# The first expert chunk: order of the low halves and of the weight splits

## Chip, cores and metric

The kernel runs on one core of one Trainium2 chip. The metric is the device time of one execution in microseconds. It is measured several times, and the median counts. A profiled execution gives the rows below.

## What is computed

The kernel computes a graph layer and, on its result, a mixture-of-experts layer over N = 1250 tokens of D = 512 features. The change touches only the second:

```python
def _moe(x, router_w, w_gate, w_up, w_down):        # E, K = 8, 2; hidden H = 1024
    flat = x.reshape(-1, d)
    logits = flat @ router_w.T
    topk_vals, topk_idx = jax.lax.top_k(logits, K)
    topk_w = jax.nn.softmax(topk_vals, axis=-1)
    dense_w = zeros((s, E)).at[arange(s)[:, None], topk_idx].add(topk_w)
    g = jnp.einsum('sd,edh->esh', flat, w_gate)
    u = jnp.einsum('sd,edh->esh', flat, w_up)
    y = jnp.einsum('esh,ehd->esd', jax.nn.silu(g) * u, w_down)
    return jnp.einsum('esd,se->sd', y, dense_w)
# x = x + gnn(layernorm(x), edges);  x = x + moe(layernorm(x))
```

## The kernel before

The five engines run queues of their own, written out by hand, and meet at semaphores. After the graph layer and the routing, the tokens are sorted into chunks of up to 352 rows (`CAP`), each for one expert. With these inputs there are eight chunks, one for each of the eight experts. A chunk has three row groups of 128, 128 and 96 rows (`SUBS`).

**Split numbers.** Every product of the stage is computed from high and low halves: a value is copied to fp32r (high) by ScalarE, and VectorE subtracts that from the value (low). `three` (lines 1074, 1076, 1078) then issues three products: high by high, high by low, low by high.

**Rows.** GpSimd gathers a chunk's rows by indirect DMA (`rows_of`, line 382), then the old output rows (`old_rows`, line 390). TensorE turns each row group into PSUM (`turn_rows`, line 1254; `turn`, line 1068). ScalarE writes the high half `rT_h` (`rows_high`, line 553) and VectorE the low half `rT_l` (`rows_low`, line 949). The turn of the third row group uses the first one's PSUM bank again, so it waits for the chunk's first low half.

**Weights.** An expert's weights come in six pieces of 1 MB: 0 to 3 are gate and up, 4 and 5 are down. SP loads each into one of three buffers `raw` (`load_gu`, `load_dn`, `rest`), ScalarE writes the high half (`high`, line 508), VectorE the low half (`low`, line 864). Piece q uses buffer q mod 3, and SP loads a buffer again only when VectorE has split the piece in it (semaphore `s_wl`). In the first chunk piece 0 is split before the stage begins, and the copies of pieces 0 to 3 are issued ahead of `rows_high`.

**A chunk on TensorE.** `gate_up` (line 1270) waits for the chunk's three low halves, then runs eight column groups m: 12 products for gate and 12 for up. Two groups use one piece. Group m waits until the SiLU (gate) and the product (up) of group m - 2 have freed its bank. In chunk 0 the products for the slot weights (`slot_weights`, line 1266) stand ahead of group 5. `down` (line 1286) follows, one call for each row group, with the turns of the next chunk's rows between: groups 0 and 1 turned, `down(n, 0)`, group 2 turned, `down(n, 1)`, `down(n, 2)`.

**A hidden block** m is, in order: SiLU on ScalarE (line 559), product with up on VectorE (955), high copy on ScalarE (563), low half on VectorE (958). `down(n, 0)` needs the low half of block k for its step k.

**Order in chunk 0.** VectorE: low half of rows 0, split of piece 1, low halves 1 and 2, split 2, block 0, split 3, block 1, the products `slotW` (line 1011), block 2, split 4, block 3, split 5, blocks 4 and 5, the three copies of the slot weights (lines 1021 and 1023), blocks 6 and 7. Then, if the chunk ends its expert (`flag`, `If`), the splits of pieces 0 to 2 of the next expert, and then the loop over the other chunks. In that loop the first low halves of rows come first, and the next expert's pieces 0, 1 and 2 are handled ahead of blocks 2, 4 and 6. ScalarE: high halves of the rows, blocks 0 to 7 with piece 4 behind block 0 and piece 5 behind block 1, then the flag, and pieces 0 to 2 of the next expert.

Of the kernel before, what the change touches and what calls it, by code (L numbers as in the profile page):

```python
# [19 lines left out]
def gnn_moe_program(nc, x, src, dst, edge_attr, W1, b1, W2, b2, gamma, beta,  # L20
# [7 lines left out]
    N, D = x.shape  # L28
    E = src.shape[0]
    NX, _, H = w_gate.shape  # L30
    NT = -(-N // P)
    LASTN = N - (NT - 1) * P
# [14 lines left out]
    NSUB = len(SUBS)  # L47
# [14 lines left out]
    GUC, DC = 4, 2  # L62
# [16 lines left out]
    with ExitStack() as ctx:  # L79
# [118 lines left out]
        def sems(names):  # L198
            return [sem(n) for n in names.split()]
# [19 lines left out]
        s_tab, s_hotr, s_slot, s_sloti = sems("s_tab s_hotr s_slot s_sloti")  # L219
# [14 lines left out]
        def chunk(n):  # L234

            return bass.ds(n, 1) if not isinstance(n, int) else slice(n, n + 1)

        def flag(engine, row, n):

            return engine.value_load(tile_v[0:1, row, chunk(n)], min_val=0, max_val=1)  # L240

        def expert_of(engine, n):
            return engine.value_load(tile_v[0:1, 0, chunk(n)], min_val=0, max_val=NX - 1)
# [94 lines left out]
        def _(pool):  # L338
# [39 lines left out]
            def rows_of(n):  # L378
                for i, (_, w) in enumerate(SUBS):
                    if n:  # L380
                        pool.wait_ge(s_rt, NSUB * (n - 1) + i + 1)
                    pool.indirect_dma_start(rows[0:w, i, :], None, x2_dram[:, :], column(slot_i, n, i)  # L382
                                            ).then_inc(s_rows[i], 16)

            def old_rows(n):

                if n:
                    pool.wait_ge(s_added, 16 * NSUB * n)
                for i, (_, w) in enumerate(SUBS):
                    pool.indirect_dma_start(old[0:w, i, :], None, out[:, :], column(slot_i, n, i)  # L390
                                            ).then_inc(s_old[i], 16)
# [32 lines left out]
        def _(act):  # L424
# [68 lines left out]
            for n, (lo, w) in enumerate(CHUNKS):  # L493
                for m in range(KD):
                    i = n * KD + m
# [9 lines left out]
            def high(q, e):  # L505

                act.wait_ge(s_raw[q % SRING], 32 * (e * 2 + (q // SRING + 1)))
                act.copy((gu_h + dn_h)[q][:, :], raw[:, q % SRING, :]).then_inc(s_wh, 1)  # L508
# [41 lines left out]
            def rows_high(n, i):  # L550
                a, w = SUBS[i]
                act.wait_ge(s_rt, n * NSUB + (i + 1))
                act.copy(rT_h[:, :, a:a + w], ps[:, 4 + i % 2, :].rearrange("p (k n) -> p k n", k=KD)[:, :, 0:w]
                         ).then_inc(s_rh, 1)
# [10 lines left out]
            def hidden(n, m):  # L565
                silu(n, m)
                hidden_high(n, m)

            def piece_used(n, q):
                act.wait_ge(s_gu, n * 2 * KH + 2 * MPP * (q + 1))  # L570
# [3 lines left out]
            high(3, 0)  # L574
            for i in range(NSUB):
                rows_high(0, i)
            for m in range(KH):
                hidden(0, m)
                if m < DC:
                    high(GUC + m, 0)  # L580
            act.wait_ge(s_tab, 1)
            ends = flag(act, 1, 0)
            with act.If(ends):
                e = expert_of(act, 0) + 1
                for q in range(3):
                    piece_used(0, q)
                    high(q, e)
            last = act.value_load(last_i[0:1, 0:1], min_val=SURE - 1, max_val=CHUNK - 1)
            with act.Fori(0, last) as j:
                n = within(j)  # L590
                ends, next_ends = flag(act, 1, n), flag(act, 1, n + 1)
# [6 lines left out]
                with act.If(ends):  # L598
                    e = expert_of(act, n) + 1
# [14 lines left out]
        def _(dve):  # L614
# [10 lines left out]
            def link(ins):  # L625
                fresh(ins)
                settled()
# [233 lines left out]
            def low(q, e):  # L861

                dve.wait_ge(s_wh, e * PARTW + (q + 1))
                dve.tensor_tensor((gu_l + dn_l)[q][:, :], raw[:, q % SRING, :], (gu_h + dn_h)[q][:, :].bitcast(F32),  # L864
                                  ALU.subtract).then_inc(s_wl, 1)
# [80 lines left out]
            def rows_low(n, i):  # L946
                a, w = SUBS[i]
                dve.wait_ge(s_rh, n * NSUB + (i + 1))
                dve.tensor_tensor(rT_l[:, :, a:a + w], ps[:, 4 + i % 2, :].rearrange("p (k n) -> p k n", k=KD)[:, :, 0:w],  # L949
                                  rT_h[:, :, a:a + w].bitcast(F32), ALU.subtract).then_inc(s_rl, 1)  # L950

            def hidden(n, m):
                dve.wait_ge(s_sig, n * KH + (m + 3))
                dve.wait_ge(s_gu, n * 2 * KH + (2 * m + 2))
                dve.tensor_tensor(act_m[:, m % 2, :], act_m[:, m % 2, :], ps[:, 2 + m % 2, 0:CAP], ALU.mult  # L955
                                  ).then_inc(s_hid, 1)
                dve.wait_ge(s_hh, n * KH + (m + 1))
                dve.tensor_tensor(hT2_l[:, m, :], act_m[:, m % 2, :], hT2_h[:, m, :].bitcast(F32), ALU.subtract
                                  ).then_inc(s_hl, 1)
# [39 lines left out]

            dve.sem_inc(s_hid, 2)  # L1000
            dve.sem_inc(s_hl, 2)
            rows_low(0, 0)
            low(1, 0)
            rows_low(0, 1)
            rows_low(0, 2)
            low(2, 0)
            hidden(0, 0)
            low(3, 0)
            hidden(0, 1)
            for i in range(3):  # L1010
                dve.tensor_tensor(slotW[:, :, i, :], slotE[:, :, :],
                                  w_part[:, i, :].unsqueeze(2).broadcast_to([P, 2 * NT, SLOTS]), ALU.mult
# [4 lines left out]
            low(5, 0)  # L1017
            hidden(0, 4)
            hidden(0, 5)
            dve.wait_ge(s_wslot, 1)  # L1020
            link(dve.tensor_copy(w_slot[:, :], ps[:, 6, 2 * SLOTS:3 * SLOTS]))
            for i in (1, 0):
# [1 line left out]
                                              in0=w_slot[:, :] if i else w_sum[:, :], scalar=1.0 / 2048,  # L1024
                                              in1=ps[:, 6, i * SLOTS:(i + 1) * SLOTS], op0=ALU.mult, op1=ALU.add))
            dve.sem_inc(s_ysb, 1)
            hidden(0, 6)
            hidden(0, 7)
            ends = flag(dve, 1, 0)
            with dve.If(ends):  # L1030
                e = expert_of(dve, 0) + 1
                for q in range(3):
                    low(q, e)

            last = dve.value_load(last_i[0:1, 0:1], min_val=SURE - 1, max_val=CHUNK - 1)
            with dve.Fori(0, last) as j:
                n = within(j)
                ends, next_ends = flag(dve, 1, n), flag(dve, 1, n + 1)
# [8 lines left out]
                with dve.If(ends):  # L1047
                    e = expert_of(dve, n) + 1
# [296 lines left out]
```

## Time and profile before

| what | us |
|---|---|
| runs (3): lowest, median, highest | 782.81, 785.6, 786.1 |
| the profiled execution, device time | 783.8 |
| its span | 781.8 |
| TensorE busy (share of the span) | 694.7 (89%) |
| VectorE busy | 469.0 (60%) |
| ScalarE busy | 358.8 (46%) |
| GpSimd busy | 253.3 (32%) |

The expert stage runs from about 366 us to the end. Times in the rows are microseconds from the start of the span. DVE is VectorE, ACT ScalarE, PE TensorE, POOL GpSimd, and a trailing q stands for an engine's sequencer. PEclk is the clock that TensorE was granted, as a share of 2.4 GHz. A number in brackets at the end of a timeline row is the idle time of the engine before it, and what ended it.

### The profile page before, as it was taken

The page shows a single profiled execution, that of the slowest core. Times are in us where ns is not written, and L with a number is a line of the kernel's source. Part 1 is how long each engine was busy: PE and PEld are TensorE (multiplying, and loading weights), DVE is VectorE, ACT ScalarE, POOL GpSimd, SP SyncE. Part 2 cuts the span into 40 slices and gives each one's busy share as a digit, 9 for nine tenths or more (in the row PEclk, how much of TensorE's full clock was granted, in tenths as well). Part 3 has the DMA queues.
Part 4 walks back from the last instruction along what each step waited for, and adds up shares of the span by engine and source line. Part 5 has one row for each costly group of instructions (what it writes and reads, how often), then busy time and mean ns, then how long its engine had stood idle before and what let it go on. Part 6 is the DMA issues. An engine that isn't in the chain of part 4 may idle for free.

```text
span 781.8 us, 11866 instructions
## 1 busy us (share of the span) xinstructions
PE 694.7 (89%) x3331; PEld 540.5 (69%) x3332; DVE 469.0 (60%) x801; ACT 358.8 (46%) x406; POOL 253.3 (32%) x242
## 2 busy tenths in 40 slices
PE   0567797999999899994997999999999999999994
PEld 0433343444444788692895998989989899898993
DVE  7467787887877444868756555545555455554420
ACT  2467676876775431552424452524425254252310
POOL 1577777777730000001400503315032150321301
PEclk9879899999999899985998999999999999999998
DMA  8989999999992013073736643736437364372100
GB/s 295 362 272 394 405 398 409 369 407 402 401 380 81 0 54 108 1 258 93 241 109 230 217 145 113 262 122 223 137 120 255 131 220 136 126 247 80 43 1 34
DMA packets 72591, 161.79 MB, mean 207 GB/s; under 512 B 6361, under 2 KB 39145, under 8 KB 67576
## 3 DMA queue, kind: packets, MB, share of 16 engines
q1 hardware_dynamic: 51808, 98.52, 35.3%
q0 software_dynamic: 17888, 57.63, 20.3%
q10 hardware_dynamic: 2872, 5.37, 2.0%
q8 instruction: 11, 0.18, 0.1%
q14 instruction: 12, 0.10, 0.0%
HBM read 148.63 MB, written 13.51 MB: 207 GB/s over the span
## 4 chain that ended last, share of the span: by engine, by line
PE 66%; POOL 13%; issue 6%; DVE 6%; DMA 4%; ACT 2%; DVEq 1%; ACTq 0%; POOLq 0%
PE ps L1074 19%; PE ps L1078 19%; PE ps L1076 18%; POOL xg L357 13%; PE ps L1122 6%; DMA xg<-xn_rows,srcT 3%; PE ps L1068 3%; DVE stats L642 1%; PE ps L1217 1%; DMA x_sb<-in_x_dram 1%; DVE gu_l L864 1%; DMA xn_rows<-xn 1%; DVEq L729 0%; DVE onehot L734 0%; PE ps L1249 0%
## 5 line engine op out<-in xcount | busy, mean ns | idle before, releaser
L1122 PE MATMUL ps<-ea,onehot 128*128 128x512 f32 (+1 forms) x386 | 184.8, 628 | 33.4 <-DVE onehot L734 33.1
L357 POOL DMA_INDIRECT xg<-xn_rows,srcT x157 | 150.2, 957 | 69.2 <-issue 46.6
L1074 PE MATMUL ps<-rT_h,gu_h 128*128 128x352 f32 x512 | 165.2, 323 | 1.6 <-DVE rT_l L949 1.6
L1078 PE MATMUL ps<-rT_h,gu_l 128*128 128x352 f32 x512 | 165.4, 323 | 0.0
L1076 PE MATMUL ps<-rT_l,gu_h 128*128 128x352 f32 x512 | 164.6, 321 | 0.0
L1122 PEld LDWEIGHTS ps<-ea,onehot 128*128 128x128 f32 (+1 forms) x386 | 73.4, 199 | 114.6 <-issue 102.9
L398 POOL DMA_INDIRECT out_dram<-y_sb,target x24 | 23.8, 990 | 290.4 <-DVE y_sb L966 283.4
L710 DVE TENSOR_TENSOR ea<-ea,ps 128x1024 f32<-128x1024 f32 (+1 forms) x79 | 92.2, 1207 | 24.1 <-ACT ps L461 24.1
L461 ACT COPY ps<-xg 128x1024 f32<-128x1024 f32 (+1 forms) x79 | 77.6, 1006 | 61.5 <-DMA xg<-xn_rows,srcT 38.0
L1074 PEld LDWEIGHTS ps<-rT_h,gu_h 128*128 128x128 f32 x512 | 96.1, 188 | 2.6 <-DVE rT_l L949 2.1
L1078 PEld LDWEIGHTS ps<-rT_h,gu_l 128*128 128x128 f32 x512 | 97.0, 189 | 0.0
L1076 PEld LDWEIGHTS ps<-rT_l,gu_h 128*128 128x128 f32 x512 | 96.2, 188 | 0.3
L864 DVE TENSOR_TENSOR gu_l<-raw,gu_h 128x2048 fp32r<-128x2048 f32 x32 | 73.5, 2302 | 36.2 <-ACT gu_h L508 33.8
L382 POOL DMA_INDIRECT rows<-x_rows,slot_i x24 | 40.9, 1704 | 151.7 <-DVE slot_i L940 143.7
L563 ACT CAST hT_h<-act_m 128x352 fp32r<-128x352 f32 x64 | 31.1, 487 | 117.3 <-DVE act_m L955 117.3
L1074 PE MATMUL ps<-dn_h,hT_h 128*128 128x512 f32 (+1 forms) x192 | 77.5, 404 | 0.0
L466 ACT ACTIVATE ea<-ea 128x2048 f32<-128x2048 f32 (+1 forms) x40 | 75.0, 1874 | 4.3 <-DVE ea L710 4.3
L1078 PE MATMUL ps<-dn_h,hT_l 128*128 128x512 f32 (+1 forms) x192 | 76.4, 398 | 0.0
L1076 PE MATMUL ps<-dn_l,hT_h 128*128 128x512 f32 (+1 forms) x192 | 76.1, 396 | 0.0
L508 ACT CAST gu_h<-raw 128x2048 fp32r<-128x2048 f32 x32 | 60.7, 1908 | 21.5 <-DMA raw<-in_L_ffn_w_up_dram 13.9
L508 ACT CAST dn_h<-raw 128x2048 fp32r<-128x2048 f32 x16 | 29.8, 1908 | 78.0 <-PE ps L1078 75.1
L734 DVE TENSOR_TENSOR onehot<-node,dstT 128x128 f32 (+1 forms) x193 | 47.4, 288 | 27.8 <-PE ps L1122 22.4
(189 smaller groups left out, 828.6 us busy)
## 6 DMA issues: line engine op xcount, KB each, us to landing
ea<-in_edge_attr_dram SPq DMA_DIRECT2D x39, 1024.0 KB, 8.0
raw<-in_L_ffn_w_gate_dram SPq DMA_DIRECT2D x32, 512.0 KB, 4.2
raw<-in_L_ffn_w_up_dram SPq DMA_DIRECT2D x32, 512.0 KB, 5.4
raw<-in_L_ffn_w_down_dram SPq DMA_DIRECT2D x32, 512.0 KB, 4.3
xg<-xn_rows,srcT POOLq DMA_INDIRECT x157, 7.8
x_sb<-in_x_dram SPq DMA_DIRECT2D x3, 768.0 KB, 6.2
xn_rows<-xn ACTq DMA_DIRECT2D x3, 768.0 KB
out_dram<-x_sb SPq DMA_DIRECT2D x1, 2304.0 KB
```

Source lines behind the costliest of these rows:

```text
L357: pool.indirect_dma_start(xg[0:parts, g % RING, j, :], None, xn_dram[:, :], bass.IndirectOffsetOnAxis(ap=srcT[0:parts, g, j:j + 1], axis=0 ...
L382: pool.indirect_dma_start(rows[0:w, i, :], None, x2_dram[:, :], column(slot_i, n, i)).then_inc(s_rows[i], 16)
L461: act.copy(ps[:, 4 + h * HJ:4 + h * HJ + n, :], xg[:, r, h * HJ:h * HJ + n, :]).then_inc(s_xgp, HALVES if width < J else 1)
L466: act.activation(ea[:, r, 0:width, :], ea[:, r, 0:width, :], ACT.Relu).then_inc(s_msg, 1)
L508: act.copy((gu_h + dn_h)[q][:, :], raw[:, q % SRING, :]).then_inc(s_wh, 1)
L710: dve.tensor_tensor(ea[:, r, h * HJ:h * HJ + n, :], ea[:, r, h * HJ:h * HJ + n, :], ps[:, 4 + h * HJ:4 + h * HJ + n, :], ALU.add).then_inc ...
L734: dve.tensor_tensor(onehot[:, j, :], node[:, bass.ds(k * P, P)], dstT[:, bass.ds(g, 1), j].broadcast_to([P, P]), ALU.is_equal).then_inc(s_ ...
L864: dve.tensor_tensor((gu_l + dn_l)[q][:, :], raw[:, q % SRING, :], (gu_h + dn_h)[q][:, :].bitcast(F32), ALU.subtract).then_inc(s_wl, 1)
L1074: pe.matmul(o, lh, rh, start=first, stop=False, skip_group_check=True)
L1076: pe.matmul(o, lh, rl, start=False, stop=False, skip_group_check=True)
L1078: ins = pe.matmul(o, ll, rh, start=False, stop=last, skip_group_check=True)
L1122: pe.matmul(acc, onehot[0:parts, j, :], ea[0:parts, r, j, :], start=(j == 0), stop=(j == width - 1)).then_inc(s_seg, J // width)
```

## The change

In chunk 0 VectorE now computes all three low halves of the rows first, then splits piece 1. The splits of pieces 2 and 3 come behind hidden blocks 0 and 1. On ScalarE the copies of pieces 4 and 5 come behind blocks 1 and 2 (before: 0 and 1). The flag is read at the start of the chunk on both engines. The next expert's pieces 0, 1 and 2 are copied behind blocks 4, 5 and 6 on ScalarE and split behind blocks 5, 6 and 7 on VectorE, each under its own `If`. The copies of the slot weights stand behind block 6, where they stood behind block 5. No computation is added or left out.

```diff
--- before.py
+++ after.py
@@ -574,17 +574,17 @@
             high(3, 0)
             for i in range(NSUB):
                 rows_high(0, i)
+            act.wait_ge(s_tab, 1)
+            ends = flag(act, 1, 0)
             for m in range(KH):
                 hidden(0, m)
-                if m < DC:
-                    high(GUC + m, 0)
-            act.wait_ge(s_tab, 1)
-            ends = flag(act, 1, 0)
-            with act.If(ends):
-                e = expert_of(act, 0) + 1
-                for q in range(3):
-                    piece_used(0, q)
-                    high(q, e)
+                if 1 <= m <= DC:
+                    high(GUC + m - 1, 0)
+                q = m - 4
+                if 0 <= q < 3:
+                    with act.If(ends):
+                        piece_used(0, q)
+                        high(q, expert_of(act, 0) + 1)
             last = act.value_load(last_i[0:1, 0:1], min_val=SURE - 1, max_val=CHUNK - 1)
             with act.Fori(0, last) as j:
                 n = within(j)
@@ -999,14 +999,19 @@
 
             dve.sem_inc(s_hid, 2)
             dve.sem_inc(s_hl, 2)
-            rows_low(0, 0)
+            ends = flag(dve, 1, 0)
+
+            def low_next(q):
+                with dve.If(ends):
+                    low(q, expert_of(dve, 0) + 1)
+
+            for i in range(NSUB):
+                rows_low(0, i)
             low(1, 0)
-            rows_low(0, 1)
-            rows_low(0, 2)
+            hidden(0, 0)
             low(2, 0)
-            hidden(0, 0)
+            hidden(0, 1)
             low(3, 0)
-            hidden(0, 1)
             for i in range(3):
                 dve.tensor_tensor(slotW[:, :, i, :], slotE[:, :, :],
                                   w_part[:, i, :].unsqueeze(2).broadcast_to([P, 2 * NT, SLOTS]), ALU.mult
@@ -1017,6 +1022,8 @@
             low(5, 0)
             hidden(0, 4)
             hidden(0, 5)
+            low_next(0)
+            hidden(0, 6)
             dve.wait_ge(s_wslot, 1)
             link(dve.tensor_copy(w_slot[:, :], ps[:, 6, 2 * SLOTS:3 * SLOTS]))
             for i in (1, 0):
@@ -1024,13 +1031,9 @@
                                               in0=w_slot[:, :] if i else w_sum[:, :], scalar=1.0 / 2048,
                                               in1=ps[:, 6, i * SLOTS:(i + 1) * SLOTS], op0=ALU.mult, op1=ALU.add))
             dve.sem_inc(s_ysb, 1)
-            hidden(0, 6)
+            low_next(1)
             hidden(0, 7)
-            ends = flag(dve, 1, 0)
-            with dve.If(ends):
-                e = expert_of(dve, 0) + 1
-                for q in range(3):
-                    low(q, e)
+            low_next(2)
 
             last = dve.value_load(last_i[0:1, 0:1], min_val=SURE - 1, max_val=CHUNK - 1)
             with dve.Fori(0, last) as j:
```

## Rows read from the trace of the kernel before

**Rows 1.** The profile's page, its first line.

```profile
span 781.8 us, 11866 instructions
```

**Rows 2.** Waits, 418 to 782, TensorE: us in total, times, longest us.

```profile
PE ps L1068 <- DVE rT_l L949: 5.0, 1, 5.0
```

**Rows 3.** Chain of waits, 360 to 422: start us, us, what.

```profile
371.83 2.20 DVE gu_l L864
...
374.03 1.07 DVE rT_l L949 x2
```

**Rows 4.** TensorE's timeline, first chunk: start us, us, instruction [idle before <-releaser].

```profile
375.15 0.43 PE L1074 MATMUL ps<-rT_h,gu_h 128*128 128x352 f32 x1 [1.60 <-DVE rT_l L949]
...
394.59 1.40 PE L1266 MATMUL ps<-slotW,hot 128*128 128x135 f16 x20
...
407.32 1.04 PE L1068 MATMUL ps<-ident,rows 128*128 128x128 f32 x8
...
408.11 0.47 PE L1074 MATMUL ps<-dn_h,hT_h 128*128 128x512 f32 x1
...
413.53 0.40 PE L1078 MATMUL ps<-dn_h,hT_l 128*128 128x512 f32 x1
...
418.95 0.90 PE L1068 MATMUL ps<-ident,rows 96*128 96x96 f32 x4 [5.02 <-DVE rT_l L949]
...
423.12 0.44 PE L1078 MATMUL ps<-dn_h,hT_l 128*128 128x512 f32 x1
```

**Rows 5.** TensorE's timeline, third row group and ninth product of a later chunk.

```profile
469.60 0.49 PE L1068 MATMUL ps<-ident,rows 96*128 96x96 f32 x4
...
471.80 0.40 PE L1078 MATMUL ps<-dn_h,hT_l 128*128 128x512 f32 x1
```

**Rows 6.** Stretches: us, engines' busy time, PEclk, DMA share, GB/s.

```profile
373.00:375.00 2.00, 0.55 (x3) 0.05 (x1) 2.00 (x3) 0.41 (x1) 1.85 (x1) 1.00 0.42 119
...
414.00:419.00 5.00, 0.05 (x1) 0.05 (x1) 5.00 (x4) 2.14 (x3) 0.00 (x0) 0.74 0.73 224
...
419.00:423.00 4.00, 4.00 (x12) 3.32 (x13) 1.71 (x3) 2.28 (x2) 1.03 (x1) 0.50 1.01 366
```

**Rows 7.** VectorE's timeline, first chunk.

```profile
379.40 0.52 DVE L955 TENSOR_TENSOR act_m<-act_m,ps 128x352 f32<-128x352 f32 x1 [2.10 <-PE ps L1078]
...
380.48 0.53 DVE L958 TENSOR_TENSOR hT_l<-act_m,hT_h 128x352 fp32r<-128x352 f32 x1 [0.55 <-ACT hT_h L563]
...
380.92 2.32 DVE L864 TENSOR_TENSOR gu_l<-raw,gu_h 128x2048 fp32r<-128x2048 f32 x1
...
384.78 3.10 DVE L1011 TENSOR_TENSOR slotW<-slotE,w_part 128x900 f16<-128x900 f16 x3
...
401.48 0.20 DVE L1021 COPY w_slot<-ps 128x45 f32<-128x45 f32 x1
```

**Rows 8.** ScalarE's timeline, first chunk.

```profile
372.94 0.48 ACT L553 CAST rT_h<-ps 128x384 fp32r<-128x384 f32 x1 [0.41 <-PE ps L1068]
...
387.16 1.91 ACT L508 CAST dn_h<-raw 128x2048 fp32r<-128x2048 f32 x1 [2.86 <-DMA raw<-in_L_ffn_w_down_dram]
```

**Rows 9.** Chain of waits, 407 to 425.

```profile
415.58 0.18 DVEq L1035
...
418.22 0.69 DVE rT_l L949
```

**Rows 10.** VectorE's timeline, loop: a split behind a branch, one waiting for ScalarE.

```profile
423.15 2.29 DVE L864 TENSOR_TENSOR gu_l<-raw,gu_h 128x2048 fp32r<-128x2048 f32 x1 [0.34 <-issue]
...
459.02 2.29 DVE L864 TENSOR_TENSOR gu_l<-raw,gu_h 128x2048 fp32r<-128x2048 f32 x1 [1.74 <-ACT gu_h L508]
```

**Rows 11.** Tile raw, 360 to 470: landing times of the weight pieces.

```profile
DMA to landing us min/median/max: 3.5/5.1/9.4
```

**Rows 12.** GpSimd's timeline: a gather's issue beside a split, one without.

```profile
372.54 2.31 POOL L382 DMA_INDIRECT rows<-x_rows,slot_i  x1 [0.30 <-issue]
...
378.39 0.96 POOL L390 DMA_INDIRECT old<-out_dram,slot_i  x1 [0.30 <-issue]
```

## Prediction

> **What bounds the kernel now.** I read first the page's span [rows 1], then the waits, to find where TensorE stands still in the stage that the change touches. The expert stage begins when the first rows of tokens are gathered (about 366 us) and runs to the end. From 418 us on the view of waits has a single row for TensorE [rows 2]: it waits once, 5.0 us, and then never again to the end. So after that wait the end is set by TensorE alone, and a microsecond won before it is a microsecond won at the end, as long as no new wait appears.
>
> Next the chain of waits at the start of the stage [rows 3]. VectorE runs a low half of rows, then the split of weight piece 1 (2.20 us), then the other two low halves (1.07 us). TensorE's first product needs all three low halves, and starts at 375.15 after 1.60 us of idle [rows 4]. Piece 1 itself is first read two column groups later.
>
> Then TensorE's timeline over the first chunk [rows 4]. Gate and up are eight column groups; the first five take 394.59 - 375.15 = 19.44 us, 3.89 each. Then come the 20 small products for the slot weights and three more groups, to 407.32: 12.73 us, less 3 x 3.89 leaves 1.1 for the slot weights. `down(0, 0)` starts at 408.11 and issues its last product at 413.53. In a later chunk [rows 5] the turn and eight products take 2.20 us, some 0.24 from start to start, so here the turn could have started about 0.23 behind that product, at 413.76; it starts at 418.95. So 5.19 us are lost standing still.
>
> The clock rows [rows 6] tell the rest. While TensorE stood still the granted clock fell (mean 0.74 from 414 to 419), and from 419 to 423 it was 0.50, the 1.2 GHz level, with the engine busy throughout. From the turn to the ninth product behind it takes 423.12 - 418.95 = 4.17 us [rows 4] against 471.80 - 469.60 = 2.20 us [rows 5]. That is another 1.97 us. Ahead of the first product TensorE had idled 1.6 us, and the clock there stayed at 1.00.
>
> Why the turn was late: the third turn waits for the first low half of chunk 1, and VectorE reached that at 418.22 [rows 9] because three weight splits for expert 1 stood in front of it, each behind a ScalarE copy that started only when the first chunk's hidden work was over.
>
> **Part 1, the low halves first.** Nothing is removed, and piece 1's split moves behind the three low halves. The third low half then waits for ScalarE's copy, which ended at 372.94 + 0.48 = 373.42 [rows 8]; with about 0.55 us of its own (half of the 1.07) it ends at 374.0, and TensorE starts at 374.05. Gain: 1.10 us. Not the whole 2.20, because ScalarE's copy is late next. Piece 1 is split from 374.0 to 376.2 and first needed at 374.05 + 2 x 3.89 = 381.8: covered by 5.6 us. The SP queue waits for each split before it reloads the buffer, so the two down-weight loads go out 2.2 us later (the first), and behind the first hidden block (the second). The flags now loaded early on VectorE and ScalarE I cost at nothing: VectorE stands idle there for ScalarE's first copy, and ScalarE's first SiLU comes only when TensorE has finished its first group. Without that cover they would cost about one branch's 0.34 us [rows 10], once on each.
>
> **Part 2, the splits spread.** A hidden block on VectorE is a product, 1.08 us to the low half, 0.44 us more: 1.52 us when nobody is late [rows 7]. A split holds the next instruction back by 2.20 us [rows 3], a ScalarE copy of a piece by 1.8 (1.91 long [rows 8], and the next instruction begins some 0.1 before an end). A branch in front of a split costs 0.34 us of issue [rows 10]; I charge 0.4 on both engines, as the load of the expert's number stands in it. With TensorE 1.10 us earlier, VectorE's order gives:
> - first hidden block 378.3 (it waited for TensorE at 379.40 before) to 379.8; piece 2 to 382.0. Hidden 1 when its product is done, 382.2 to 383.7; piece 3 to 385.9.
> - the three slot-weight products, 3.10 us [rows 7], to 389.0, needed by TensorE at 393.5. Hidden 2 to 390.5; piece 4 to 392.7; hidden 3 to 394.2; piece 5 to 396.45; hidden 4 to 398.0.
> - ScalarE copies piece 0 of expert 1 between its parts of hidden 4 and 5: its own part of hidden 4 ends at 397.5, then 0.4 + 1.8 + 0.5 for the SiLU, 400.2. Here VectorE waits 2.2 us. Hidden 5 runs to 401.7.
> - next piece 0: 402.15 to 404.35. Hidden 6 to 405.9; the three small slot-weight copies, 0.23 us each from start to start [rows 7], to 406.6; next piece 1 with its branch 406.9 to 409.1; hidden 7 to 410.65; next piece 2 from 411.05 to 413.25.
>
> ScalarE's copies of next piece 1 and 2 end at 403.4 and 407.6, ahead of the splits that need them.
>
> What TensorE needs: each group waits for the SiLU and product of two groups before. Group 5 starts at 394.6 and its SiLU is there at 392.3; group 7 at 402.4, with its SiLU at 400.2; the second half of group 4 at 374.05 + 4.5 x 3.89 = 391.6, with its product at 389.5. The tightest are in `down(0, 0)`, which starts at 407.0: the slot weights are ready at 406.6 (0.4 us), and its last rows (k = 7) are wanted at 411.9 against 410.7. So I cost the denser work inside the chunk at nothing. If the cover is gone, a late SiLU costs its lateness one for one.
>
> **Part 3, the turn of chunk 1.** TensorE is ready for it at 413.76 - 1.10 = 412.66. VectorE's next low half can start at 413.25 by its own work. But its sequencer must load the last chunk's number, enter the loop and load flags. Before, that ran from 415.58, when the third split of three was queued but not yet begun, to the low half at 418.22 [rows 9]: 2.64 us. Behind the last split's issue at 411.05 it takes between 2.20 (hidden under the split) and 2.95 (with about 0.3 to queue the split first); I take 2.75, as the row itself says 2.64: low half at 413.8, ending 0.69 later, turn at 414.5. TensorE then idles 1.85 us in place of 5.19. That is 418.95 - 414.5 = 4.45 us earlier, the 1.10 us of part 1 included. With idle of 1.85 us, close to the 1.6 us that left the clock at 1.00, I let the clock stay up: another 1.97 us. Sum 6.4 us.
>
> ScalarE's copies of chunk 1's rows come at about 411.8, behind its own loop entry and ahead of VectorE. The loads for expert 1's pieces 3 to 5 leave SP 4 to 10 us earlier than now. ScalarE's wait for piece 3 from DMA goes too, but TensorE did not depend on it.
>
> **Bounds.** The loop entry: 2.20 to 2.95 us, which is 413.25 to 414.0 for the low half. The clock: 0 to 1.97 us won. The transfer of piece 5: issued at 382.1 now; a landing takes 3.5 to 9.4 us [rows 11], so 385.6 to 391.5, against 390.0 when ScalarE comes for it. Before, ScalarE stood 2.86 us for the same piece [rows 8]. Late by 1.5 us at most, it moves every later VectorE step by that: 0 to 1.5 us, and I take 0, as fewer gathers run beside it now. On the other side the gain ends at 1.10 + 5.19 + 1.97 = 8.3 us, when TensorE never waits at the turn; past that nothing is left to win, as it waits for nobody later.
>
> A rule against the change. The gathers' issues took 2.31 us beside a split and 0.96 us without one [rows 12], while the split beside the slow one (the first of [rows 3]) held VectorE for 2.20 us, no longer than I charge: GpSimd gave way, VectorE did not. The Trainium skill, "SBUF — State Buffer", section "Who interferes with whom", says that a VectorE operation with two SBUF inputs and a GpSimd instruction that reads SBUF contend for a shared port, and whichever issues first holds it while the other blocks fully. Piece 2's split now falls beside the gathers of old rows, so by that rule it could be held by as much as one issue (below, as a rival); the trace of before shows no split so held.
>
> **Rivals.** (Times are medians, from 785.6.)
> - The clock falls all the same, or the vector chain comes some tenths to a microsecond later and the idle grows enough for it to fall. For: 5.19 us of idle did it. Gain 6.4 - 1.97 = 4.4: 781.2. Chance 0.12.
> - Piece 5 lands late by 1.5 us: low half at 415.3, idle 3.3 us, the clock falls: gain 2.9 to 4.9, 781.7. Chance 0.06.
> - A split is held by a gather (0.96 us each at most): hidden 1 and all behind it 0.9 us later, gain 5.5, 780.1. Chance 0.04.
> - The three moved splits take on the loop's shape: there VectorE waits 1.74 us for ScalarE in front of each [rows 10]. Three of them add 5.2 us to the chain, the low half comes at 419.0 and the turn at 419.7, 0.7 us later than now, with idle and clock as before: 786.3, no change. Against it: ScalarE is one hidden block ahead here, which it is not in the loop. Chance 0.14.
> - Slower: ScalarE works in order, and its copy of piece 5 stands ahead of the SiLU that group 5 of TensorE needs at 394.6. A landing later than 394.6 - 1.8 - 0.5 = 392.3 stops TensorE one for one, and one later than 392.3 + 6.4 = 398.7 makes the kernel slower: 16.6 us from issue to landing, where the longest seen is 9.4. At 20 us it would stop TensorE for 9.8 us, 3.4 more than the gain, and with a clock that falls inside the chunk 5.4: 791.0. Chance 0.04.
>
> **The numbers.** The forecast has 0.60. The profiled execution took 783.8 us around a span of 781.8; the median of the runs is 785.6, 1.8 above it, and its runs spread from 782.81 to 786.1. Span 781.8 - 6.4 = 775.4, execution 777.4, median 785.6 - 6.4 = 779.2. The range: down to the full 8.3 (777.3) and a little of the runs' spread, 776.5; up over the clock and the transfer cases to 783.0. Left out are the no-change and slower cases, 0.18. A half per cent, about what a measurement of this kernel can tell from no change, is 3.9 us: faster by more holds the forecast, the clock and port cases and two thirds of the transfer case, 0.80; within it 0.16; slower 0.04.
>
> **What would show it.** In the profile after: TensorE's first gate product 1.1 us earlier, fed by the low halves back to back; no wait of TensorE inside the chunk; the wait at the turn 1.3 to 2.1 us; a granted clock of 1.00 behind it; expert 1's first two splits between hidden blocks and the third just ahead of the loop; from the turn on, every TensorE distance as before. The prediction is wrong if the first chunk's VectorE chain ends later than 416, if `down(0, 0)` waits inside, or if a new TensorE wait appears behind 420.

## The result and the profile after

The changed kernel takes 777.71 us (median of 5 runs, 775.35 to 779.56), the kernel before 783.13 us (median of 5, 782.0 to 786.1). The medians lie 5.4 us apart. The ratio estimated from all the runs is 0.9923, with a 95% interval of 0.9898 to 0.9949: 6.0 us faster, between 4.0 and 8.0.

The span of the profiled execution fell from 781.8 [rows 1] to 774.0 us:

```profile
span 774.0 us, 11882 instructions
```

Not all of these 7.8 us belong to the change. The graph stage in front differs from one execution to the next. So all stage times below begin at the row where VectorE writes the slot table, the last row that the change cannot have moved. First this row before, on VectorE's timeline:

```profile
366.08 0.21 DVE L940 TENSOR_SCALAR slot_i<-ps 128x45 int32<-128x45 f32 x1 [0.32 <-PE ps L1249]
```

and the same timeline after the change, with what stands behind it in the first chunk:

```profile
364.71 0.21 DVE L940 TENSOR_SCALAR slot_i<-ps 128x45 int32<-128x45 f32 x1 [0.32 <-PE ps L1252]
...
372.26 0.56 DVE L949 TENSOR_TENSOR rT_l<-ps,rT_h 128x384 fp32r<-128x384 f32 x1 [0.18 <-ACT rT_h L553]
...
372.73 2.28 DVE L864 TENSOR_TENSOR gu_l<-raw,gu_h 128x2048 fp32r<-128x2048 f32 x1
...
377.12 0.52 DVE L955 TENSOR_TENSOR act_m<-act_m,ps 128x352 f32<-128x352 f32 x1 [2.11 <-PE ps L1081]
...
378.64 2.28 DVE L864 TENSOR_TENSOR gu_l<-raw,gu_h 128x2048 fp32r<-128x2048 f32 x1
...
398.74 0.52 DVE L955 TENSOR_TENSOR act_m<-act_m,ps 128x352 f32<-128x352 f32 x1 [2.00 <-ACT act_m L559]
...
400.66 2.29 DVE L864 TENSOR_TENSOR gu_l<-raw,gu_h 128x2048 fp32r<-128x2048 f32 x1 [0.32 <-issue]
...
406.01 2.29 DVE L864 TENSOR_TENSOR gu_l<-raw,gu_h 128x2048 fp32r<-128x2048 f32 x1 [0.95 <-DVE w_slot L1030]
...
410.11 2.29 DVE L864 TENSOR_TENSOR gu_l<-raw,gu_h 128x2048 fp32r<-128x2048 f32 x1 [0.29 <-issue]
...
412.38 1.29 DVE L949 TENSOR_TENSOR rT_l<-ps,rT_h 128x512 fp32r<-128x512 f32 x2
```

From the slot table to the end it was 781.8 - 366.08 = 415.72 us before and 774.0 - 364.71 = 409.29 us after: 6.43 us less. TensorE's timeline after the change shows where:

```profile
372.87 0.43 PE L1077 MATMUL ps<-rT_h,gu_h 128*128 128x352 f32 x1 [0.51 <-DVE rT_l L949]
```

```profile
405.04 1.04 PE L1071 MATMUL ps<-ident,rows 128*128 128x128 f32 x8
...
411.25 0.39 PE L1081 MATMUL ps<-dn_h,hT_l 128*128 128x512 f32 x1
...
413.13 0.55 PE L1071 MATMUL ps<-ident,rows 96*128 96x96 f32 x4 [1.49 <-DVE rT_l L949]
...
415.38 0.40 PE L1081 MATMUL ps<-dn_h,hT_l 128*128 128x512 f32 x1
```

The first product waits 0.51 us instead of 1.60 [rows 4]. The last product of `down(0, 0)` is at 411.25, and the turn behind it waits 1.49 us instead of 5.02. The ninth product behind the turn comes 2.25 us later, as in a later chunk [rows 5], where it took 4.17 before. The stretches of the profile show why. In each row stand the length, the busy time of PE, PEld, DVE, ACT and POOL, and then PEclk, the DMA share and GB/s. The clock that had been 0.50 [rows 6] stays at 1.00.

```profile
414.00:419.00 5.00, 5.00 (x23) 4.07 (x22) 3.09 (x3) 0.20 (x1) 3.06 (x1) 1.00 0.58 214
...
419.00:423.00 4.00, 4.00 (x19) 2.80 (x18) 0.75 (x1) 0.00 (x0) 1.00 (x1) 1.00 1.02 326
```

The stage in four stretches (us): slot table to first gate product, on to the turn of chunk 1's third row group, on to the ninth product behind it, on to the end. All kernels of this study stand in it; the last ten rows are profiles of the runs below. A "filler" there is TensorE work that nobody needs, and "number a constant" has the next expert's number written as 1.

| kernel | to first product | to turn | to ninth | to end | sum |
|---|---|---|---|---|---|
| before | 9.07 | 43.80 | 4.17 | 358.68 | 415.72 |
| changed | 8.16 | 40.26 | 2.25 | 358.62 | 409.29 |
| low halves first, alone | 8.11 | 44.44 | 4.17 | 358.58 | 415.30 |
| the same, two copies later | 8.29 | 43.80 | 4.17 | 359.21 | 415.47 |
| splits spread, alone | 9.01 | 40.16 | 2.28 | 358.55 | 410.00 |
| before, filler at the turn | 9.44 | 43.65 | 2.22 | 358.57 | 413.88 |
| changed, no ScalarE lead | 8.14 | 41.68 | 3.36 | 359.06 | 412.24 |
| changed, no branches | 8.09 | 38.37 | 2.23 | 358.94 | 407.63 |
| changed, copies in the gap | 8.03 | 38.89 | 2.26 | 358.58 | 407.76 |
| the same, number a constant | 8.24 | 38.37 | 2.19 | 358.56 | 407.36 |
| changed, again | 8.38 | 40.15 | 2.26 | 358.57 | 409.36 |
| number a constant, again | 8.01 | 38.36 | 2.20 | 358.54 | 407.11 |

The gain of 6.43 is 0.91 + 3.54 + 1.92 + 0.06. The slot table's own time lay between 363.04 and 369.10 us in these profiles. That is why medians of whole executions tell differences of 1 or 2 us badly, and the stretches tell them better: the changed kernel's two profiles differ by 0.07 us in the sum.

### The profile page after: what moved, and what is told of

Read it like the earlier page. It is cut to its first block, busy times and chain, and to the rows that moved or that the text cites. A ratio compares the mean times of both kernels' runs of the same rounds, so it can differ in the third digit from the quotient of the medians.

```text
span 774.0 us, 11882 instructions
## 1 busy us (share of the span) xinstructions
PE 692.0 (89%) x3331; PEld 538.6 (70%) x3332; DVE 468.6 (61%) x801; ACT 358.5 (46%) x406; POOL 252.9 (33%) x242
## 4 chain that ended last, share of the span: by engine, by line
PE 68%; POOL 9%; DVE 8%; issue 6%; DMA 4%; ACT 2%; DVEq 2%; ACTq 0%; POOLq 0%
PE ps L1077 18%; PE ps L1081 17%; PE ps L1079 17%; PE ps L1125 11%; POOL xg L357 9%; PE ps L1071 3%; DMA xg<-xn_rows,srcT 2%; DVE stats L642 1%; PE ps L1220 1%; DVEq L729 1%; DVE onehot L734 1%; DVE gu_l L864 1%; DMA x_sb<-in_x_dram 1%; DVE dn_l L864 1%; DMA xn_rows<-xn 1%
## 5 line engine op out<-in xcount | busy, mean ns | idle before, releaser
L398 POOL DMA_INDIRECT out_dram<-y_sb,target x24 | 25.7, 1072 | 284.2 <-DVE y_sb L966 281.2
L382 POOL DMA_INDIRECT rows<-x_rows,slot_i x24 | 37.6, 1565 | 150.3 <-DVE slot_i L940 142.3
L966 DVE SCALAR_TENSOR_TENSOR y_sb<-ps,w_slot,old 128x512 f32<-128x512 f32 (+1 forms) x24 | 18.0, 749 | 74.2 <-PE ps L1081 74.2
```

## The experiments

**Part 1 alone: low halves first.** Built on the kernel before:

```diff
-            rows_low(0, 0)
-            low(1, 0)
-            rows_low(0, 1)
-            rows_low(0, 2)
+            for i in range(NSUB):
+                rows_low(0, i)
+            low(1, 0)
             low(2, 0)
```

> The kernel before with part 1 alone: three low halves first, then the splits of pieces 1 and 2; the next expert's splits stay behind the last hidden block. My theory (the end is set by TensorE, and each of its waits counts once): the wait at the first gate product falls from 1.60 to 0.5 us, the wait at the turn of chunk 1 stays at 5.0 to 5.2 with the clock at half behind it, as the splits in front of it follow the last hidden block, which moves with TensorE. From the slot table's row to the end 1.1 us less than before. Rival (the vector chain sets the turn by itself): the turn stays where it was, its wait grows to 6.1 us, gain 0.

Measured: 783.91 us against 783.29, ratio 1.0003 (0.998 to 1.0026). The first product comes 0.96 us earlier, the turn's wait is 5.04 us, and yet the stage gains only 0.42 in place of 1.1. The rival, a wait of 6.1 us, is wrong, but so is a part of my theory: a new wait stands inside the chunk. TensorE's waits from 386 to 400, one row:

```profile
PE ps L1073 <- ACT act_m L559: 0.6, 1, 0.6
```

Its cause is on ScalarE's timeline:

```profile
385.85 1.91 ACT L508 CAST dn_h<-raw 128x2048 fp32r<-128x2048 f32 x1 [3.34 <-DMA raw<-in_L_ffn_w_down_dram]
...
390.97 1.91 ACT L508 CAST dn_h<-raw 128x2048 fp32r<-128x2048 f32 x1 [1.78 <-DMA raw<-in_L_ffn_w_down_dram]
...
392.78 0.46 ACT L559 ACTIVATE act_m<-ps 128x352 f32<-128x352 f32 x1
```

ScalarE stands 3.34 us for piece 4, whose load left SP only when VectorE had split piece 1, and 1.78 us for piece 5. It works in order, so the SiLUs behind these copies come late, and TensorE waits 0.6 us.

**The same with the two copies one block later,** as in the changed kernel:

```diff
-                if m < DC:
-                    high(GUC + m, 0)
+                if 1 <= m <= DC:
+                    high(GUC + m - 1, 0)
```

> Part 1 alone as tried before, and ScalarE's copies of pieces 4 and 5 one block later, behind blocks 1 and 2, as in the changed kernel. With part 1 alone ScalarE stood 3.34 us for piece 4 in front of block 1's SiLU, and TensorE waited 0.6 us for a SiLU later. My theory (a piece that lands late behind the wrong block holds the SiLU, in ScalarE's order): that wait of TensorE goes, and from the slot table to the end it takes 0.9 to 1.1 us less than before, the wait at the turn still 5.0. Rival (VectorE's two splits back to back hold block 0): TensorE still waits 0.6 us, gain 0.4.

Measured: 782.23 us against 783.4, ratio 0.9991 (0.9966 to 1.0016). From the first product to the turn it takes 43.80 us, as before, where the copies in their old place made it 44.44. So the late piece behind the wrong block was the cause. Up to the ninth product the stage gains 0.78 us, somewhat less than the 0.9 to 1.1 I expected. In the last stretch this profile is 0.53 us longer than that of before, so that only 0.25 us is left of the gain. TensorE has no wait there, but its clock rose later. The first microsecond behind the ninth product, in the kernel before and then in this one:

```profile
423.12:424.12 1.00, 1.00 (x6) 0.82 (x5) 0.97 (x1) 0.00 (x0) 0.00 (x0) 0.95 1.04 403
```

```profile
424.79:425.79 1.00, 1.00 (x4) 0.81 (x3) 0.97 (x1) 0.00 (x0) 0.00 (x0) 0.50 1.07 416
```

From the ninth product to the fifth behind it took 1.21 us before (423.12 to 424.33) and 1.75 here (424.79 to 426.54), 0.54 more, which is the whole difference. The wait ahead was 5.02 us in both, and yet the half clock lasted about 1 us longer in this one; why is open. On the whole execution neither kernel can be told from before.

**Part 2 alone: splits spread.** Built on the changed kernel:

```diff
-            for i in range(NSUB):
-                rows_low(0, i)
-            low(1, 0)
+            rows_low(0, 0)
+            low(1, 0)
+            rows_low(0, 1)
+            rows_low(0, 2)
             hidden(0, 0)
```

> The changed kernel with part 1 undone: piece 1 is split behind the first low half again. My theory: the wait at the first product is 1.60 us again, the whole chunk moves back by 1.1 us, VectorE with it, the wait at the turn stays at 1.5 us and the clock stays up. From the slot table's row to the end 5.4 us less than before, 1.0 to 1.1 more than in the changed kernel. Rival (VectorE's own work sets the turn): its chain does not move back, the wait at the turn shrinks to 0.4 us and the gain of 6.4 us stays whole.

Measured: 778.22 us against 783.29, ratio 0.9935 (0.991 to 0.9961). TensorE's two waits of the stage:

```profile
PE ps L1072 <- DVE rT_l L949: 1.6, 1, 1.6
...
PE ps L1078 <- DVE rT_l L949: 1.5, 1, 1.5
```

The stage takes 410.00 us, 5.72 less than before. The theory holds: the wait at the turn is 1.6 us and does not shrink to 0.4, because VectorE's chain starts from TensorE's first groups and moves with them. The two parts add: up to the ninth product this part gains 5.59 us and the other, with its copies one block later, 0.78; together 6.37, which is what the changed kernel gains there.

**The clock: a filler at the turn.** Built on the kernel before. The first pass of TensorE's loop is written out ahead of the loop (those lines are left out here), and has 20 products that nobody reads:

```diff
                 down(n, 0, e)
+                if isinstance(n, int):
+                    keep_warm(20, 0)
                 turn_rows(n + 1, 2)
```

> The kernel before, with 20 products into a free PSUM bank between the first chunk's first down part and the turn that waits 5.0 us; TensorE's first pass of the loop is written out ahead of it for that. They only keep TensorE busy. My theory (half of the clock's 1.97 us and no more hangs on the idle): the turn starts where it does now, 0.23 us per product follows behind it instead of 0.43, the granted clock is 1.00 there, and from the slot table to the end it takes 1.9 to 2.0 us less than before. Rival (the eight slow products are due to something else, such as a busy DMA or VectorE): the clock is 0.50 there as before, gain 0.

Measured: 781.56 us against 783.4, ratio 0.9971 (0.9953 to 0.999). TensorE at the turn, and the windows there:

```profile
412.83 4.49 PE L1187 MATMUL ps<-node,ones 128*128 128x512 f16 x20
...
418.11 0.52 PE L1068 MATMUL ps<-ident,rows 96*128 96x96 f32 x4 [0.78 <-DVE rT_l L949]
```

```profile
414.00:419.00 5.00, 4.22 (x23) 2.14 (x22) 5.00 (x5) 1.20 (x3) 0.00 (x0) 1.00 0.89 281
...
419.00:423.00 4.00, 4.00 (x19) 3.25 (x18) 0.77 (x2) 2.28 (x2) 1.04 (x1) 1.00 1.03 373
```

The turn comes as late as before, but the clock behind it is 1.00 and the ninth product follows in 2.22 us. The DMA share there is 1.03, as high as before, so a busy DMA did not make those products slow: the rival is out. That is the 1.95 us of the clock by themselves: the stage gains 1.84, with a start that is 0.37 us later in this profile and a stretch to the turn 0.15 shorter.

**ScalarE without its lead.** Built on the changed kernel:

```diff
-                q = m - 4
+                q = m - 5
```

> The changed kernel with ScalarE's copies of the next expert's pieces 0 to 2 one block later (behind blocks 5, 6, 7), each just ahead of VectorE's split of it: the shape that the loop has. My theory, from the changed kernel's rows: block 5 loses its wait of 2.0 us, the first two splits start where they do now or 0.1 later, only the third waits for its copy, 1.3 us later than now; the turn's wait grows from 1.5 to 2.8 us; 1.3 us slower than the changed kernel if the clock stays up, up to 3.2 if it falls. Rival (the one of my prediction): VectorE waits 1.74 us in front of each of the three splits, 5.2 us on the chain, wait at the turn 6 to 7 us, and the time of the kernel before.

Measured: 779.62 us against 783.4, ratio 0.9956 (0.9931 to 0.9981). The three splits on VectorE's timeline:

```profile
400.31 2.29 DVE L864 TENSOR_TENSOR gu_l<-raw,gu_h 128x2048 fp32r<-128x2048 f32 x1 [1.64 <-ACT gu_h L508]
...
405.74 2.29 DVE L864 TENSOR_TENSOR gu_l<-raw,gu_h 128x2048 fp32r<-128x2048 f32 x1 [1.04 <-ACT gu_h L508]
...
411.15 2.29 DVE L864 TENSOR_TENSOR gu_l<-raw,gu_h 128x2048 fp32r<-128x2048 f32 x1 [1.61 <-ACT gu_h L508]
```

All three wait for ScalarE, as the rival had it (1.64, 1.04, 1.61 us). But block 5 ahead of them no longer waits 2.0 us for ScalarE (it waits 0.81 us, for TensorE), and the second wait replaces the 0.95 us that stood there. Measured from the first product (372.50 here, 372.87 in the changed kernel) the splits stand at 27.81, 33.24 and 38.65 us, against 27.79, 33.14 and 37.24. Only the third is late, by 1.4. The turn waits 3.15 us, and then the clock falls:

```profile
414.18 0.55 PE L1071 MATMUL ps<-ident,rows 96*128 96x96 f32 x4 [3.15 <-DVE rT_l L949]
```

```profile
413.00:414.00 1.00, 0.00 (x0) 0.00 (x0) 1.00 (x2) 1.00 (x1) 0.00 (x0) 1.00 0.00 0
...
414.00:415.00 1.00, 0.82 (x6) 0.79 (x7) 1.00 (x3) 0.31 (x2) 0.00 (x0) 1.00 0.26 61
...
415.00:416.00 1.00, 1.00 (x4) 0.77 (x4) 0.84 (x2) 0.24 (x1) 0.00 (x0) 0.56 1.03 385
...
416.00:418.00 2.00, 2.00 (x7) 1.52 (x6) 1.80 (x1) 0.00 (x0) 1.67 (x1) 0.50 0.83 309
```

The stage loses 2.95 us against the changed kernel: 1.42 in the chain, 1.11 up to the ninth product, and 0.44 behind it, where products still run at half the clock for 1 us.

**Without branches.** Built on the changed kernel, on both engines:

```diff
-                with dve.If(ends):
-                    low(q, expert_of(dve, 0) + 1)
+                low(q, 1)
...
-                    with act.If(ends):
-                        piece_used(0, q)
-                        high(q, expert_of(act, 0) + 1)
+                    piece_used(0, q)
+                    high(q, 1)
```

The test of the flag and its load are left out; with these inputs it is true here.

> The changed kernel without the three branches and expert numbers on VectorE and ScalarE in chunk 0: the next expert's number is written as the constant 1, which it is with these inputs. My theory (the sequencer's work in front of each split stands in VectorE's chain at 0.3 us, and 0.95 us where it follows the slot-weight copies): the first low half of chunk 1 comes 0.9 to 1.2 us earlier, the wait at the turn falls from 1.5 to about 0.4 us, the kernel is 1.0 us faster than the changed one. Rival (the loop's entry sets that low half, from some earlier point): the low half does not move, gain 0.

Measured: 774.4 us against 783.29, ratio 0.9893 (0.9864 to 0.9923). The low half of chunk 1 follows the last split at once, and the turn waits for nobody:

```profile
403.91 2.29 DVE L862 TENSOR_TENSOR gu_l<-raw,gu_h 128x2048 fp32r<-128x2048 f32 x1
...
407.63 2.28 DVE L862 TENSOR_TENSOR gu_l<-raw,gu_h 128x2048 fp32r<-128x2048 f32 x1
...
409.83 1.28 DVE L947 TENSOR_TENSOR rT_l<-ps,rT_h 128x512 fp32r<-128x512 f32 x2
```

```profile
410.83 0.49 PE L1067 MATMUL ps<-ident,rows 96*128 96x96 f32 x4
```

The stage takes 407.63 us, 1.66 less than the changed kernel, more than the 1.0 I gave it: the wait at the turn (1.49) is gone altogether. Up to the ninth product it gains 1.98. It loses 0.32 again at the very end, where VectorE's last operation starts 0.91 us behind the start of TensorE's last product (762.24 against 761.33) and in the changed kernel 0.53 (764.21 against 763.68); what held it is open. The rival is out: the last split starts at 407.63 and the low half 2.20 us later, so the loop's entry is hidden under the split.

**The copies of the slot weights in VectorE's gap.** Built on the changed kernel; the wait, the three copies and the semaphore move:

```diff
             hidden(0, 4)
+            dve.wait_ge(s_wslot, 1)
+            link(dve.tensor_copy(w_slot[:, :], ps[:, 6, 2 * SLOTS:3 * SLOTS]))
...
+            dve.sem_inc(s_ysb, 1)
             hidden(0, 5)
```

> The changed kernel with the three copies of the slot weights behind hidden block 4, where VectorE stood idle 2.0 us for ScalarE's SiLU of block 5, instead of behind block 6. My theory: they cost nothing there, and take 0.7 us of copies and 0.65 us of waiting for them out of the chain: the low half of chunk 1 comes 1.3 us earlier, the wait at the turn falls from 1.5 to 0.2 to 0.3 us, 1.2 us faster than the changed kernel. Rival (block 5 is late by the copies): hidden 5 starts later by up to 0.7 us and the gain is halved.

Measured: 776.15 us against 783.29, ratio 0.9904 (0.987 to 0.9939). Block 5 and the second split on VectorE's timeline:

```profile
399.71 0.52 DVE L955 TENSOR_TENSOR act_m<-act_m,ps 128x352 f32<-128x352 f32 x1 [1.40 <-ACT act_m L559]
...
405.74 2.29 DVE L864 TENSOR_TENSOR gu_l<-raw,gu_h 128x2048 fp32r<-128x2048 f32 x1 [0.31 <-issue]
```

Block 5 still waits for ScalarE, so the copies cost nothing, and the split's wait falls from 0.95 to 0.31 us. The turn waits 0.36 us and the stage takes 407.76 us, 1.53 less than the changed kernel, 1.37 of it ahead of the turn. The rival, half the gain, is out.

**Both: copies in the gap, and the number a constant.** The branch stays; the first chunk is always expert 0's, so the next is 1. ScalarE's `high` is changed in the same way, and the copies stand as in the kernel above:

```diff
                 with dve.If(ends):
-                    low(q, expert_of(dve, 0) + 1)
+                    low(q, 1)
```

> The version that should beat both: the copies of the slot weights behind block 4, and the next expert's number written as 1 (the first chunk is always expert 0's) under branches that stay. My theory: the turn's wait of 0.36 us goes to 0, as a split's branch costs less without the number's load; from the slot table to the end 407.4 to 407.6 us, 1.8 less than the changed kernel, 8.2 less than before, which is all that TensorE's waits of this stage had to give but the 0.5 at the start. Rival (the loop's entry, 2.3 us from the last split's issue, sets the low half): 407.8, as with the copies moved alone.

Measured: 777.89 us against 783.4, ratio 0.9926 (0.9901 to 0.9951). The stage takes 407.36 us, TensorE has no wait at the turn, and the splits stand without a gap:

```profile
406.00 2.28 DVE L864 TENSOR_TENSOR gu_l<-raw,gu_h 128x2048 fp32r<-128x2048 f32 x1
...
409.71 2.29 DVE L864 TENSOR_TENSOR gu_l<-raw,gu_h 128x2048 fp32r<-128x2048 f32 x1
...
411.92 1.28 DVE L949 TENSOR_TENSOR rT_l<-ps,rT_h 128x512 fp32r<-128x512 f32 x2
```

So the stage did as expected, but the median was no lower than the changed kernel's 777.71. That one comes from other runs, so both kernels ran once more, on one chip.

> The changed kernel once more, on the same chip as the next run. The stage's time from the slot table to the end should be 409.3 us, as in its first profile, within 0.3. Its median against the kernel before: 0.992, within 0.003. If the graph stage in front, which spread over 4.7 us between the profiles so far, carries the differences between medians, then the two kernels of this call differ by 1.9 us in the stage and by anything from 0 to 4 in the median.

> The copies of the slot weights behind block 4 and the next expert's number as a constant, once more beside the changed kernel on one chip. Theory: TensorE waits at no turn, the stage takes 407.4 us, 1.9 less than the changed kernel's, and the median is 1.9 us below the changed kernel's, if enough runs even out the stage in front. Rival: what the stage gains is lost elsewhere in the runs without a profile, and the medians are the same, as they were across two calls (777.89 and 777.71).

Measured, against 783.03 us: the changed kernel 776.85 (0.9929, 0.9904 to 0.9954), the other 774.67 (0.9889, 0.9866 to 0.9911). In the stage they take 409.36 and 407.11 us. The medians differ by 2.2 us, the stage by 2.25. The rival is not borne out in this pair, though the intervals of the two ratios still overlap: that this version beats the changed kernel is shown by four profiles, two of each, and by one pair of medians out of two.

## Why the prediction held, and where its steps were off

I forecast 6.4 us less; the ratio gives 6.0 and the stage 6.43. The level of 779.2 rested on a median of 785.6 for the kernel before, which more runs put at 783.13. The three parts and their causes are borne out. That the sum meets the stage to a few hundredths is luck: terms of VectorE's chain were off by up to 0.65 us, against each other.

- **That TensorE sets the end, so that each of its waits counts once.** Held in every kernel. The last stretch lies between 358.54 and 358.68 us in nine of the twelve profiles. The three longer ones are told above: in two the half clock reached into it, and in one VectorE's last operation came late. The gain's upper bound of 8.3 us was a little low: the fastest kernel gained 8.61 in the stage.
- **Start, 1.10 us.** The wait fell by 1.09 (1.60 to 0.51). The stretch shrank by 0.91 only, as the second row group came later in this profile (its high half began 6.06 us behind the slot table, against 5.86). Over all profiles the stretch is 8.16 us on average where the low halves come first and 9.17 where they do not. That ScalarE's copy is late next was right: it ended at 371.75 + 0.48 = 372.23 (ScalarE's rows below), and the low half began at 372.26.
- **VectorE's chain.** From the first product, my times for the three moved splits were 28.10, 32.85 and 37.0 us; measured 27.79, 33.14 and 37.24. Up to the first of them the chain ran 0.31 us ahead of my sum, mostly because ScalarE's SiLU for block 5 came 0.28 us sooner than I had it. Then came the largest error of one term. I said that I charge 0.4 us for a branch, but the sum has only 0.3 in front of the second split (406.6 to 406.9), and there, behind the linked copies of the slot weights, it took 0.95; behind a block it was 0.32 and 0.29. In the code each copy's write is waited for (`link`), and the branch and the number's load come only after that, with no VectorE work queued to cover them. That this is the reason is read from the code; the runs show that the same branch took 0.31 us once the copies had been moved away.
- **The loop's entry, 2.75 us behind the last split's start.** It took 2.27 (410.11 to 412.38): nearly hidden, close to the bound of 2.20. This made good what the branch had cost, and the turn waited 1.49 us, not 1.85.
- **The clock, 1.97 us.** It stayed up behind 1.49 us of idle (1.62 in the kernel with part 2 alone and in the changed kernel's second profile), and gave 1.92; the filler gave 1.95 by itself.
- **Cost of nothing inside the chunk.** TensorE never waited there, but one cover was thinner than I said. I looked at piece 5 and found piece 4 late instead, which I had not costed. ScalarE's timeline after the change:

```profile
371.75 0.48 ACT L553 CAST rT_h<-ps 128x384 fp32r<-128x384 f32 x1 [0.39 <-PE ps L1071]
...
383.43 1.92 ACT L508 CAST dn_h<-raw 128x2048 fp32r<-128x2048 f32 x1 [1.41 <-DMA raw<-in_L_ffn_w_down_dram]
...
388.66 1.91 ACT L508 CAST dn_h<-raw 128x2048 fp32r<-128x2048 f32 x1
...
396.44 1.91 ACT L508 CAST gu_h<-raw 128x2048 fp32r<-128x2048 f32 x1 [0.26 <-issue]
```

It waits 1.41 us for piece 4 and not at all for piece 5. The copies' move by one block, which I had passed over as free, is what keeps this away from TensorE: without it part 1 loses 0.6 of its 1 us.
- **The rival with the loop's shape** was priced wrong. I added three waits of 1.74 us to the chain. The kernel without the lead has such waits, and its chain is only 1.4 us longer: a wait that takes the place of another costs the difference. The clock, which I left out of its price as unchanged, then fell and doubled it.
- **The slower rival's mechanism** is real (the kernel with part 1 alone shows it), but it stays at 0.6 us.
- **The clock rival** did not come about with 1.49 us of idle; it did in the kernel whose turn waits 3.15 us.
- **The port.** GpSimd's timeline of the changed kernel, three issues of gathers:

```profile
372.41 0.92 POOL L382 DMA_INDIRECT rows<-x_rows,slot_i  x1 [0.30 <-issue]
...
373.63 2.21 POOL L390 DMA_INDIRECT old<-out_dram,slot_i  x1 [0.30 <-issue]
...
377.40 0.92 POOL L390 DMA_INDIRECT old<-out_dram,slot_i  x1 [0.30 <-issue]
```

The first was running when the split of piece 1 began at 372.73. Neither was held: the issue took 0.92 us, as without a split, and the split 2.28 us, like every other. The second began during that split and took 2.21 us. So GpSimd gave way where it came second, and VectorE gave way in neither order. The Trainium skill's page "SBUF — State Buffer", section "Who interferes with whom", has whichever issues second block; for the split these rows do not bear that out. My port rival (a split held by 0.9 us) did not come about. It could not have come about where I looked for it: the last issue ended at 378.32, and the split of piece 2 began at 378.64.

## What to carry to other kernels

Where one engine sets the end, price each of its waits once, and add the clock that a long one brings down. Work put between two others is free only where the receiving engine stands idle: look for that gap by name (here the 2.0 us in front of block 5), and move there what has no deadline. When a transfer's release moves, move its consumer on an engine that works in order as well, or it will hold what stands behind it.

## What the runs showed that I had not expected

- A branch with a register load costs VectorE 0.3 us behind ordinary work, 0.95 behind linked small operations, and nothing visible where only the flag is tested: in the kernel with the constant number the splits at 406.00 and 409.71 have no idle time in front of them.
- The clock did not fall while TensorE idled 3.15 us, but about 1 us after it had resumed: the windows show 1.00 from 413 to 415 and 0.56 from 415 to 416. In the kernel before it fell during the 5.0 us of idle (mean 0.74 from 414 to 419 [rows 6]). A wait can so be paid for after it is over.
- Taking away 0.29 to 0.95 us of sequencer work in front of three splits gave 1.66 us in the stage, a quarter of what the whole change gave.
- The same wait of 5.02 us cost 2.0 us of clock in the kernel before and 2.5 us in the kernel with part 1 and the copies later: how long the clock stayed down behind the wait differed between the two profiles.
